# Second attention of a four-layer network: from weights stationary and values moving to values stationary and weights moving

## The chip, the cores and the metric

The kernel runs on one core of one Trainium2 chip. The metric is the device time of one execution in microseconds (us). The four layers (each a spatial mixer and a feed-forward part) run one after another in one launch.

## The reference, cut to what matters

The input x is 4 x 56 x 56 x 64, float32. The change touches the spatial mixer of the third layer, attention in shifted windows: the image is normed over its 64 channels, rolled by 3 pixels in both directions, cut into 8 x 8 windows of 7 x 7 = 49 pixels, and in each window, for each of 8 heads of 8 channels:

```python
S = (q * 8 ** -0.5) @ k.T + rel_pos_table[index] + mask   # 49 x 49, mask 0 or -100
A = softmax(S, axis=-1)
o = A @ v                                                 # 49 x 8
y = concat(o over heads) @ proj_weight.T + proj_bias
```

The result is rolled back and added to x. All of it is in float32. There are 4 images, 256 windows and 2048 heads of windows.

## The kernel before, in words

`window_layer` (line 1922) first norms and turns X into `xT` (channels on partitions; partitions 0 to 63 hold images 0 and 1, 64 to 127 images 2 and 3). It then runs 16 iterations (NIT), each one a row of 8 windows of two images at once (the halves h of the partitions). An iteration has two batches (bt 0 and 1) of four windows (WB); batch number nb is 2 x iteration + bt. The eight heads are four groups g by two numbers k, and a group has 32 partitions of its own.

The steps of a batch, with their lines:

- Projection, once an iteration (L2033 TensorE, L2123 ScalarE): eight products of 392 columns give q and k; four PSUM banks (`psQ` = `psM` and `psT`) go round, and ScalarE takes each product out with its bias.
- Scores (L2043): 64 products, q stationary (64 columns), k moving (64 columns, of which 49 are keys), into `psS`, eight tiles of the array at a time (four groups of rows by two of columns).
- Values (L2057): 16 products, x stationary (64 columns), value weights moving, into `psM`; VectorE copies them into `v` (L2197), where a group has 16 channels and 2 columns of ones (VC = 18).
- Softmax: VectorE adds the table (L2201), takes the maximum (L2203) and subtracts it (L2204), each over 2048 elements of a partition (32 rows of 64, 15 of each padding); ScalarE takes the exponential (L2128).
- `turn_and_mix`: for each window four transposes (L2080) into `psT`, a copy to `prT` by ScalarE (L2136), and eight products (L2071) with the 49 queries of `prT` stationary and the 18 columns of `v` moving. The result has queries on partitions; its columns of ones hold the sums. The order is T0, T1, M0, T2, M1, T3, M2, M3 (T transposes, M products).
- `norm`: VectorE takes the reciprocal of 32 sums (L2214) and multiplies (L2218), twice a batch.
- `finish` (L2090): four products turn the result back to channels on partitions, ScalarE copies it with the value bias to `yt` (L2140), and after batch 1 one product with the output weights (L2095) follows, which ScalarE takes into the image `ye` (L2146 to L2149).

A product in float32 is two TensorE instructions, each with a weight load of its own; a transpose is one. The order of each engine is written out by hand, and semaphores join them; each engine works its instructions strictly in that order. TensorE's order in an iteration is:

```python
with pe.Fori(1, NIT) as it:
    scores(it, 0, it * 2)                        # projection first
    values(it, 0, it * 2)
    turn_and_mix(1, it * 2 - 1, it * 2 + 1)
    scores(it, 1, it * 2 + 1)
    finish(it - 1, 1, it * 2 - 1)
    values(it, 1, it * 2 + 1)
    turn_and_mix(0, it * 2, it * 2 + 2)
    finish(it, 0, it * 2)
```

VectorE goes through `front` (value copy and softmax) of batch 0, `norm` of batch 1 of the iteration before, `front` of batch 1, `norm` of batch 0. ScalarE goes through the projection, `back` of batch 1 (copies of `prT`, then `yt`), the output, the exponential of batch 0, `back` of batch 0, the exponential of batch 1. GpSimd clears tiles at the start and then cuts each row of windows into `xw` (L2010 to L2013) as soon as the values of the row before are made. SyncE issues the 15 loads at the start.

## Time and profile before

| | us |
|---|---|
| time, median of 3 runs | 4352.68 (4346.39 to 4363.07) |
| the profiled execution, its own time | 4356.93 |
| its span | 4355.2 |
| TensorE busy | 3033.1 (70%) |
| VectorE busy | 2381.2 (55%) |
| ScalarE busy | 1371.1 (31%) |

In the profile PE is TensorE's products, PEld its weight loads, DVE is VectorE, ACT ScalarE, POOL GpSimd, SP SyncE. The second attention lies between 2520 and 3250 us of the span; its iterations are alike, so one of them is read closely. A matmul's record lasts longer than the array is taken by it, since records overlap; the distance of starts is what counts. The granted clock is a share of 2.4 GHz: 1.00 is 2.4 GHz and 0.50 is 1.2 GHz.

### The profile page before, as it was taken

What the parts mean: (1) busy time and instruction counts of PE and PEld (TensorE: products, weight loads), DVE (VectorE), ACT (ScalarE), POOL (GpSimd) and SP (SyncE); (2) the same over time, 40 slices, a digit from 0 to 9 for tenths busy, and PEclk for the clock granted to TensorE, in tenths of its full rate; (3) what the DMA queues carried; (4) which work ended last, traced back from release to release, by engine and by line L of the source; (5) the groups of instructions that cost most, each with busy time, mean ns of one, the idle gap of its engine ahead of it and who ended that gap; (6) DMA issues with size and microseconds to landing.
All of it is one profiled execution on the core that took longest, in us unless ns stands there. A gap on an engine that the chain in (4) does not pass through costs nothing. (4 is left out here: it accounts for less than half of the span.)

```text
span 4355.2 us, 55055 instructions
## 1 busy us (share of the span) xinstructions
PE 3033.1 (70%) x17702; PEld 1682.1 (39%) x17703; DVE 2381.2 (55%) x3066; ACT 1371.1 (31%) x1844; POOL 566.6 (13%) x765
## 2 busy tenths in 40 slices
PE   3399999999375430059999368888873437389897
PEld 2144454445264230013333156767661213332222
DVE  4798888887446432036666554434436552355554
ACT  2311111110243210035555223333333411177775
POOL 0000000000000048734555210000000010000000
PEclk8699999999698755579999665555656769599999
DMA  4400000000100281010000100000000000100001
GB/s 88 105 3 4 4 4 2 4 5 5 35 0 0 73 57 29 26 37 28 28 28 28 70 12 0 0 0 0 0 0 8 1 11 0 25 0 0 0 0 29
DMA packets 157146, 81.64 MB, mean 19 GB/s; under 512 B 125956, under 2 KB 146644, under 8 KB 155924
## 3 DMA queue, kind: packets, MB, share of 16 engines
q1 hardware_dynamic: 143636, 66.80, 8.0%
q0 software_dynamic: 13440, 13.99, 1.0%
q8 instruction: 34, 0.56, 0.1%
q14 instruction: 36, 0.29, 0.0%
HBM read 45.90 MB, written 34.84 MB: 19 GB/s over the span
## 5 line engine op out<-in xcount | busy, mean ns | idle before, releaser
L887 PE MATMUL na_psO<-xT,ident 128*128 128x448 f32 x1470 | 608.2, 570 | 64.7 <-DVE xT L697 64.6
L1899 DVE SCALAR_TENSOR_TENSOR gated_hid<-gated_psL,gated_undo,gated_sl 128x512 f32<-128x512 f32 x280 | 210.0, 750 | 412.0 <-ACT gated_sl L1857 406.2
L887 PEld LDWEIGHTS na_psO<-xT,ident 128*128 128x128 f32 x1470 | 292.5, 201 | 358.1 <-issue 265.2
L2864 DVE TENSOR_TENSOR gelu_hid<-gelu_gate,gelu_act 128x896 f32<-128x896 f32 x224 | 244.1, 1092 | 224.0 <-PE gelu_psY L2774 120.5
L693 DVE TENSOR_TENSOR xT<-na_sc,na_v 128x2800 f32<-128x2800 f32 x105 | 322.5, 3072 | 46.0 <-PE na_psO L887 36.1
L2832 ACT ACTIVATE gelu_act<-gelu_psU,gelu_b,gelu_undo 128x896 f32<-128x896 f32 x224 | 245.3, 1098 | 104.8 <-PE gelu_psU L2791 104.7
L1857 ACT ACTIVATE gated_sl<-gated_psU,gated_undo 128x512 f32<-128x512 f32 x280 | 192.4, 687 | 238.3 <-PE gated_psL L1781 237.5
L1731 POOL DMA_INDIRECT gated_y_rows<-gated_yr,gated_to x224 | 215.6, 962 | 215.0 <-DVE gated_yr L1889 161.9
L815 ACT ACTIVATE na_sc<-na_psS 128x392 f32<-128x392 f32 x105 | 52.1, 498 | 576.9 <-PE na_psS L875 576.8
L1781 PE MATMUL gated_psU<-gated_xs,gated_w 128*128 128x512 f16 x672 | 203.8, 385 | 34.0 <-DVE gated_hid L1899 33.2
L1529 POOL DMA_INDIRECT gated_sorted_x<-gated_in_rows,gated_in_seat x196 | 208.0, 1061 | 117.4 <-issue 62.2
L2774 PE MATMUL gelu_psY<-gelu_hid,gelu_w 128*64 128x448 f32 x896 | 216.3, 564 | 4.6 <-DVE gelu_hid L2864 4.6
L2791 PE MATMUL gelu_psU<-gelu_xs,gelu_w 128*128 128x448 f16 x896 | 218.4, 370 | 1.0 <-ACT gelu_act L2832 1.0
L2197 DVE COPY win_v<-win_psM 128x256 f32<-128x256 f32 x64 | 26.8, 425 | 320.8 <-PE win_psM L2057 320.6
L1769 PE MATMUL gated_psX<-gated_ident,gated_xr 128*128 128x128 f16 x224 | 21.8, 220 | 243.5 <-DMA gated_xr<-gated_sorted_x 243.5
L2071 PEld LDWEIGHTS win_psM<-win_v,win_prT 128*49 128x49 f32 x2048 | 170.7, 192 | 31.2 <-issue 20.1
L2071 PE MATMUL win_psM<-win_v,win_prT 128*49 128x18 f32 x2048 | 181.1, 244 | 0.6 <-ACT win_prT L2136 0.6
L1794 PE MATMUL gated_psY<-gated_hid,gated_wd 128*64 128x512 f32 x672 | 180.8, 617 | 0.0
L693 DVE TENSOR_TENSOR na_prod<-na_q,na_k 128x1400 f32 (+1 forms) x105 | 169.7, 1616 | 3.7 <-DVE na_pair L723 1.6
L1781 PE MATMUL gated_psL<-gated_xs,gated_w 128*128 128x512 f16 x560 | 168.0, 382 | 0.0
L875 PE MATMUL na_psS<-na_pair,ident 128*128 128x392 f32 x420 | 159.2, 502 | 0.0
L2791 PEld LDWEIGHTS gelu_psU<-gelu_xs,gelu_w 128*128 128x128 f16 x896 | 74.2, 101 | 198.9 <-issue 82.6
(507 smaller groups left out, 4985.8 us busy)
## 6 DMA issues: line engine op xcount, KB each, us to landing
gated_sorted_x<-gated_in_blank SPq DMA_DIRECT2D x1, 7392.0 KB, 25.2
gated_xr<-gated_sorted_x SPq DMA_DIRECT2D x56, 132.0 KB, 2.1
gated_out_y<-gated_y_rows SPq DMA_DIRECT2D x14, 448.0 KB, 4.9
gated_y_rows<-gated_yr,gated_to POOLq DMA_INDIRECT x224, 2.1
na_rows_o<-na_turned SPq DMA_DIRECT2D x60, 56.0 KB
na_rows_v<-na_qkv_rows SPq DMA_DIRECT2D x14, 224.0 KB, 3.2
xT<-na_rows_v SPq DMA_DIRECT2D x8, 392.0 KB, 15.5
gated_sorted_x<-gated_in_rows,gated_in_seat POOLq DMA_INDIRECT x196, 2.2
```

Source lines behind the costliest of these rows:

```text
L693: nc.vector.tensor_tensor(main, near(slice(E, E + MID), [P, K, n, MID]), slide(far[:, row, :, :]), ALU.mult).then_inc(sem, 1)
L887: last = nc.tensor.matmul(psO[parity][:, 0:HD * W], env.ident[:, :], ring[b][:, l].rearrange("p c j -> p (c j)"), start=(kr == 0 and l == ...
L1529: nc.gpsimd.indirect_dma_start(out=sorted_rows[:, :], out_offset=bass.IndirectOffsetOnAxis(ap=seat[k][:, t:t + 1], axis=0), in_=rows[k][:, ...
L1731: nc.gpsimd.indirect_dma_start(out=y_rows[:, :], out_offset=bass.IndirectOffsetOnAxis(ap=to[k][:, q:q + 1], axis=0), in_=yr[k][:, q, :], i ...
L1781: last = nc.tensor.matmul(ps[:, :], w13[p][:, bass.ds(e, 1), c0:c0 + P].rearrange("p a n -> p (a n)"), xs[k][:, :], start=(p == 0), stop=( ...
L1857: nc.scalar.activation(sl[j % 2][:, :], psU[j % 2][:, :], ACT.Silu, scale=undo1[:, :]).then_inc(s["silu"], 1)
L1899: nc.vector.scalar_tensor_tensor(hid[k][j][:, :], psL[j % 2][:, :], undo3[:, :], sl[j % 2][:, :], ALU.mult, ALU.mult).then_inc(s["prod"], 1)
L2071: last = nc.tensor.matmul(psM[w // 2][0:WN, c0:c0 + VC], prT[w % 2][:, g, h * WP:h * WP + WN], v[bt][h][:, w, g, :], start=True, stop=True)
L2774: last = nc.tensor.matmul(psY[h * C:(h + 1) * C, 0:TC], w2[:, e, j, :], hid[k % 2][:, h, :], start=False, stop=(k % NS == NS - 1))
L2791: last = nc.tensor.matmul(psU[k % 2][:, bank(h)], w1[p][:, e, j * HT:(j + 1) * HT], xs[h][:, cols(t)], start=(p == 0), stop=(p == 1))
L2832: nc.scalar.activation(act_out[k % 2][:, :, :], both(psU[k % 2]), ACT.Gelu, bias=b1[:, e, j:j + 1], scale=undo[:, :]).then_inc(s["gelu"], 1)
L2864: nc.vector.tensor_tensor(hid[k % 2][:, :, :], gate[(t * NE + e) % 2][:, :, :], act_out[k % 2][:, :, :], ALU.mult).then_inc(s["prod"], 1)
```

## The change

Values become stationary and the attention weights moving. In `mix` each product now loads 32 columns of `v` (VC = 32: 16 channels, 2 of ones, 14 of zeros) and moves 49 queries of `prT`; the four groups write four separate groups of 32 partitions of one bank, `psO`, so the result has channels on partitions and queries along the columns (392 for a batch: 2 halves, 4 windows, 49). `finish` goes away. In its place ScalarE copies `psO` to `oT`, one product with a constant matrix `sums` spreads the sums over the channels they belong to (`summing`), VectorE takes the reciprocal of 392 columns, on all 128 partitions, and multiplies 392 columns once, and the output weights (`project_out`) are two products of 392 columns, one for each half, emitted after the `turn_and_mix` of batch 0. The value bias is folded into the output bias at the start.

The keys are packed 49 wide: scores move 49 columns instead of 64, both heads of a window lie together in 98 columns, transposes have 98 columns, and softmax works on 32 rows of 49 elements. For this the values of a window are made at once for both numbers k and both halves: GpSimd writes each window twice into `xw`, one product with 98 stationary columns moves 128, and VectorE multiplies the result by a mask `keep` where it copied before. PSUM banks and the waits that guard them change with it, and so do the clearing and filling of tiles at the start. ScalarE's output now comes after `back` of batch 0.

```diff
-    VC = 18
+    VC = 32
...
+        sums = st.sb("sums", [P, P])
...
+        v = [[st.sb(f"v{bt}{h}", [KEYS, WB, 4, VC]) for h in range(2)] for bt in range(2)]
+        NP = 4 * WB * 2 * WN
+        pr = [st.sb(f"pr{bt}", [P, NP]) for bt in range(2)]
...
+        oT = [st.sb(f"oT{bt}", [P, COLS]) for bt in range(2)]
+        inv = st.sb("inv", [P, COLS])
+        o = st.sb("o", [P, 2, 2, HALF_COLS])
...
+        psV = st.ps("psV", [P, 512])
+        psO = st.ps("psO", [P, 512])
+        psQ = psT + [psV, psO]
...
-                values = [v[bt][h] for bt in range(2) for h in range(2)]
-                for tile in values:
-                    nc.gpsimd.memset(tile[:, :, :, :], 0.0).then_inc(s["cleared"], 1)
...
-                        pool.wait_ge(s["vproj"], ONE + (b * NWIN + wh) * 4)
+                        pool.wait_ge(s["vproj"], ONE + (b * NWIN + wh) * 2)
...
+                        pool.wait_ge(s["split"], ONE + (b * NWIN + wh) * 4 + 3)
+                        nc.gpsimd.nop().then_inc(s["granted"], 1)
+                        nc.gpsimd.tensor_copy(xw[:, :, 1, :], xw[:, :, 0, :]).then_inc(s["split"], 1)
...
+                def project(it, first=False):
...
+                    pe.wait_ge(s["split"], ONE + it * 4 + 3)
+                    for m, (n, k, h) in enumerate(projections):
+                        if m < 2 and not first:
...
+                            pe.wait_ge(s["turn_taken"], ONE + (it * 2 - 1) * WB)
...
+                            pe.wait_ge(s["vtaken"], ONE + it * 4)
+                            pe.wait_ge(s["out_taken"], ONE + (it - 1) * 3)
...
+                            pe.wait_ge(s["inverted"], ONE + it * 2 - 1)
...
+                        pe.wait_ge(s["taken"], ONE + it * 8 + max(m - 3, 0))
+                        nc.tensor.matmul(psQ[m % 4][:, 0:COLS], wqk[:, h, n, k, :], xw[:, :, 0, :], start=True, stop=True).then_inc(s["proj"], 1)
...
+                def scores(bt, nb):
...
                     pe.wait_ge(s["biased"], ONE + nb)
...
-                                    last = nc.tensor.matmul(psS[h * WP:(h + 1) * WP, g, (w * 2 + k) * WP:(w * 2 + k + 1) * WP],
+                                    last = nc.tensor.matmul(psS[h * WP:(h + 1) * WP, g, (w * 2 + k) * WP:(w * 2 + k) * WP + WN],
                                                             qk[0][k][h][r, window(bt * WB + w, WP)],
-                                                            qk[1][k][h][r, window(bt * WB + w, WP)], start=True, stop=True)
...
-                    for h in range(2):
-                        for w in range(WB):
-                            for k in range(2):
-                                last = nc.tensor.matmul(psM[h][k * WP:(k + 1) * WP, w * C:(w + 1) * C],
-                                                        xw[:, window(bt * WB + w, WP)], wv[:, h, k, :], start=True, stop=True)
-                        last.then_inc(s["vproj"], 1)
...
+                def values(bt, nb):
+
+                    pe.wait_ge(s["vtaken"], ONE + nb * 2)
+                    for w in range(WB):
+                        last = nc.tensor.matmul(psV[0:KEYS, w * 2 * C:(w + 1) * 2 * C], xw[:, bt * WB + w].rearrange("p s k -> p (s k)"),
+                                                wv[:, :, :].rearrange("p h c -> p (h c)"), start=True, stop=True)
+                    last.then_inc(s["vproj"], 1)
...
-                    pe.wait_ge(s["vtaken"], ONE + batches * 2)
...
                     def mix(w):
                         pe.wait_ge(s["turn_taken"], ONE + nb * WB + w + 1)
+                        if w == 0:
+
+                            pe.wait_ge(s["vtaken"], ONE + nb * 2 + 2)
+                            pe.wait_ge(s["inverted"], ONE + nb)
                         for h in range(2):
                             for g in range(4):
-                                c0 = (w % 2) * 8 * VC + (h * 4 + g) * VC
-                                last = nc.tensor.matmul(psM[w // 2][0:WN, c0:c0 + VC], prT[w % 2][:, g, h * WP:h * WP + WN],
-                                                        v[bt][h][:, w, g, :], start=True, stop=True)
+                                c0 = (h * WB + w) * WN
+                                last = nc.tensor.matmul(psO[32 * g:32 * (g + 1), c0:c0 + WN], v[bt][h][:, w, g, :],
+                                                        prT[w % 2][:, g, h * WP:h * WP + WN], start=True, stop=True)
                         last.then_inc(s["mixed"], 1)
...
-                            last = nc.tensor.transpose(psT[w % 2][:, g * P:(g + 1) * P], pr[bt][:, g, w].rearrange("p s k -> p (s k)"), env.ident[:, :])
+                            x0 = (g * WB + w) * 2 * WN
+                            last = nc.tensor.transpose(psT[w % 2][0:KEYS, g * P:(g + 1) * P], pr[bt][:, x0:x0 + KEYS], env.ident[:, :])
...
-                def finish(it, bt, nb):
...
+                def summing(bt, nb):
+
+                    pe.wait_ge(s["copied"], ONE + nb + 1)
+                    nc.tensor.matmul(psO[:, 0:COLS], sums[:, :], oT[bt][:, :], start=True, stop=True).then_inc(s["summed"], 1)
...
+                def output(it):
...
+                    pe.wait_ge(s["vtaken"], ONE + it * 4 + 8)
+                    project_out(it)
...
+                def project_out(it):
+                    pe.wait_ge(s["normed"], ONE + it * 2 + 2)
+                    for h in range(2):
+                        last = nc.tensor.matmul(psV[h * C:(h + 1) * C, 0:COLS], wp[:, :], o[:, h].rearrange("p t n -> p (t n)"), start=True, stop=True)
+                    last.then_inc(s["out_ready"], 1)
...
                 with pe.Fori(1, NIT) as it:
-                    scores(it, 0, it * 2)
-                    values(it, 0, it * 2)
-                    turn_and_mix(1, it * 2 - 1, it * 2 + 1)
-                    scores(it, 1, it * 2 + 1)
-                    finish(it - 1, 1, it * 2 - 1)
-                    values(it, 1, it * 2 + 1)
-                    turn_and_mix(0, it * 2, it * 2 + 2)
-                    finish(it, 0, it * 2)
-                turn_and_mix(1, 2 * NIT - 1, 2 * NIT)
-                finish(NIT - 1, 1, 2 * NIT - 1)
+                    project(it)
+                    scores(0, it * 2)
+
+                    pe.wait_ge(s["split"], ONE + it * 4 + 4)
+                    values(0, it * 2)
+                    turn_and_mix(1, it * 2 - 1)
+                    scores(1, it * 2 + 1)
+                    summing(1, it * 2 - 1)
+                    values(1, it * 2 + 1)
+                    turn_and_mix(0, it * 2)
+                    output(it - 1)
+                    summing(0, it * 2)
+                turn_and_mix(1, 2 * NIT - 1)
+                summing(1, 2 * NIT - 1)
+
+                pe.wait_ge(s["out_taken"], ONE + (NIT - 1) * 3)
+                project_out(NIT - 1)
...
-                def back(it, bt, nb):
...
-                    act.wait_ge(s["back"], ONE + nb + 1)
-
-                    act.wait_ge(s["out_ready"], ONE + it)
-                    nc.scalar.activation(yt[:, bt * WB * WN:(bt + 1) * WB * WN], psT[0][:, 0:WB * WN], ACT.Identity, bias=bv[:, :]).then_inc(s["back_taken"], 1)
...
+                    act.wait_ge(s["mixed"], ONE + (nb + 1) * WB)
...
+                        act.wait_ge(s["normed"], ONE + nb - 1)
+                    nc.scalar.activation(oT[bt][:, :], psO[:, 0:COLS], ACT.Copy).then_inc(s["copied"], 1)
...
                     if last:
-                        back(it - 1, 1, it * 2 - 1)
+                        back(1, it * 2 - 1, first=isinstance(it, int) and it == 1)
+                    exps(0, it * 2)
+                    back(0, it * 2, first=last is None)
+                    if last:
                         output(it - 1, *last)
-                    exps(0, it * 2)
-                    back(it, 0, it * 2)
                     exps(1, it * 2 + 1)
...
+                for bt in range(2):
+                    for h in range(2):
+                        nc.vector.tensor_copy(v[bt][h][:, :, :, :], keep[:, :, :].unsqueeze(1).to_broadcast([KEYS, WB, 4, VC])).then_inc(s["filled"], 1)
+                dve.wait_ge(s["spread"], ONE + 1)
+                tt(bp[:, :], psV[:, 0:1], bp[:, :], ALU.add).then_inc(s["folded"], 1)
...
-                        nc.vector.tensor_copy(v[bt][h][:, :, :, 0:16], psM[h][:, 0:WB * C].rearrange("p (w g x) -> p w g x", w=WB, g=4)).then_inc(s["vtaken"], 1)
+                        tt(v[bt][h][:, :, :, 0:16], vs[:, :, h].rearrange("p w (g x) -> p w g x", g=4),
+                           keep[:, :, 0:16].unsqueeze(1).to_broadcast([KEYS, WB, 4, 16]), ALU.mult).then_inc(s["vtaken"], 1)
...
-                    tt(pr[bt][:, :, :, :, :].rearrange("p g w s k -> p g (w s k)"), psS[:, :, :], t, ALU.add).then_inc(s["biased"], 1)
...
+                    tt(pr[bt][:, 0:NP].rearrange("p (g x k) -> p g x k", g=4, k=WN), psS[:, :, :].rearrange("p g (x k) -> p g x k", k=WP)[:, :, :, 0:WN],
+                       t, ALU.add).then_inc(s["biased"], 1)
...
-                def norm(nb):
...
-                        ch.done(nc.vector.reciprocal(rec[:, 2 * w2:2 * w2 + 2].rearrange("p w h g s -> p (w h g) s"),
-                                                     pv[:, :, :, :, 16:18].rearrange("p w h g x -> p (w h g) x")))
...
+                def norm(bt, nb):
+
+                    dve.wait_ge(s["summed"], ONE + nb + 1)
...
+                    nc.vector.reciprocal(inv[:, :], psO[:, 0:COLS]).then_inc(s["inverted"], 1)
+                    dve.wait_ge(s["inverted"], ONE + nb + 1)
+                    tt(o[:, :, bt], oT[bt][:, :].rearrange("p (h n) -> p h n", h=2), inv[:, :].rearrange("p (h n) -> p h n", h=2), ALU.mult)\
+                        .then_inc(s["normed"], 1)
...
                     if not first:
-                        norm(it * 2 - 1)
-                    front(1, it * 2 + 1, kind)
-                    norm(it * 2)
+                        norm(1, it * 2 - 1)
+                    front(1, it * 2 + 1, kind, first)
+                    norm(0, it * 2)
...
+    out["win_sums"] = sums.reshape(P, P)
```

## Rows read from the trace of the kernel before

**Rows 1.** The page: span and busy time of the engines.

```profile
span 4355.2 us, 55055 instructions
PE 3033.1 (70%) x17702; PEld 1682.1 (39%) x17703; DVE 2381.2 (55%) x3066; ACT 1371.1 (31%) x1844; POOL 566.6 (13%) x765
```

**Rows 2.** Projections in `psM`: shortest, median, longest ns, first and last start in us.

```profile
L2033 PE MATMUL win_psM<-win_xw,win_wqk x128: 492/851/1017, 2537.1 to 3192.4; 128*128 128x392 f32 x128
```

**Rows 3.** Stretches: busy us of PE, PEld, DVE, ACT, POOL, granted clock, DMA.

```profile
2695.00:2740.00 45.00, 39.71 (x519) 31.88 (x518) 19.37 (x31) 14.82 (x23) 0.79 (x3) 0.58 0.00 0
2838.90:2842.10 3.20, 3.20 (x5) 1.82 (x6) 0.00 (x0) 2.33 (x3) 0.00 (x0) 0.50 0.00 0
2842.20:2848.90 6.70, 5.95 (x160) 3.98 (x160) 0.00 (x0) 3.81 (x7) 0.00 (x0) 1.00 0.00 0
3055.00:3100.00 45.00, 35.77 (x525) 27.32 (x526) 18.90 (x32) 16.95 (x26) 0.79 (x3) 0.73 0.00 0
```

**Rows 4.** TensorE in order of time, one iteration: start, length, line, tiles, instructions.

```profile
2802.32 1.59 PE L2043 MATMUL win_psS<-win_k,win_q 8*64 8x64 f32 x128 [0.75 <-ACT win_k L2123]
...
2805.74 1.97 PE L2080 MATMUL win_psT<-ident,win_pr 128*128 128x128 f32 x8 [0.52 <-DVE win_v L2197]
2807.64 1.52 PE L2071 MATMUL win_psM<-win_v,win_prT 128*49 128x18 f32 x16
2809.09 1.12 PE L2080 MATMUL win_psT<-ident,win_pr 128*128 128x128 f32 x4
2810.13 1.52 PE L2071 MATMUL win_psM<-win_v,win_prT 128*49 128x18 f32 x16
...
2812.63 2.85 PE L2071 MATMUL win_psM<-win_v,win_prT 128*49 128x18 f32 x32
2815.41 2.27 PE L2043 MATMUL win_psS<-win_k,win_q 8*64 8x64 f32 x128
2817.61 1.94 PE L2090 MATMUL win_psT<-ident,win_o 49*128 49x49 f32 x8
2820.06 1.67 PE L2095 MATMUL win_psM<-win_yt,win_wp 128*128 128x392 f32 x2 [0.52 <-ACT win_yt L2140]
2822.92 1.97 PE L2057 MATMUL win_psM<-win_wv,win_xw 128*64 128x64 f32 x32 [1.19 <-ACT win_ye L2149]
2825.43 1.97 PE L2080 MATMUL win_psT<-ident,win_pr 128*128 128x128 f32 x8 [0.53 <-DVE win_v L2197]
...
2838.88 2.98 PE L2033 MATMUL win_psM<-win_xw,win_wqk 128*128 128x392 f32 x4 [0.70 <-ACT win_yt L2140]
...
2846.76 1.59 PE L2043 MATMUL win_psS<-win_k,win_q 8*64 8x64 f32 x128 [0.75 <-ACT win_k L2123]
```

**Rows 5.** ScalarE in order of time, the same iteration.

```profile
2806.97 0.60 ACT L2136 ACTIVATE win_prT<-win_psT 128x512 f32<-128x512 f32 x1 [4.78 <-PE win_psT L2080]
...
2810.24 0.60 ACT L2136 ACTIVATE win_prT<-win_psT 128x512 f32<-128x512 f32 x1 [1.90 <-PE win_psT L2080]
...
2822.75 1.92 ACT L2128 ACTIVATE win_pr<-win_pr 128x2048 f32<-128x2048 f32 x1
```

**Rows 6.** Two pairs of products of 64 columns, in another layer, at full clock.

```profile
4202.20 0.97 PE L2774 MATMUL gelu_psY<-gelu_hid,gelu_w 128*64 128x448 f32 x4
```

**Rows 7.** Groups of equal shape: count, busy us, mean ns of one, idle before.

```profile
L815 ACT ACTIVATE na_sc<-na_psS 128x392 f32<-128x392 f32 x105 | 52.1, 498 | 576.9 <-PE na_psS L875 576.8
...
L756 DVE TENSOR_TENSOR na_o<-na_psO,na_z 128x448 f32<-128x448 f32 x15 | 9.4, 624 | 0.5
...
L175 DVE RECIPROCAL win_norm_rstd<-win_norm_std 128x98 f32<-128x98 f32 x1 | 0.8, 766 | 0.4 <-ACT win_norm_std L202 0.4
```

**Rows 8.** VectorE in order of time, the same iteration.

```profile
2805.61 2.28 DVE L2201 TENSOR_TENSOR win_pr<-win_psS,win_table 128x2048 f32<-128x2048 f32 x1
...
2812.45 0.34 DVE L2214 RECIPROCAL win_rec<-win_psM 49x32 f32<-49x32 f32 x1
```

**Rows 9.** GpSimd in order of time, before the first iteration.

```profile
2525.57 1.18 POOL L1993 MEMSET win_v<- 128x288 f32 x4
```

More of the change, by code:

```diff
@@ L1945, in window_layer @@
-        mask = st.sb("mask", [P, 2, 2, WB, WP])
-        table = st.sb("table", [P, 2, 2, 4, WB, 2, WP])
-        qk = [[[st.sb(f"{n}{k}{h}", [P, NWIN * WN + 16]) for h in range(2)] for k in range(2)] for n in "qk"]
-        v = [[st.sb(f"v{bt}{h}", [P, WB, 4, VC]) for h in range(2)] for bt in range(2)]
-        pr = [st.sb(f"pr{bt}", [P, 4, WB, 2, WP]) for bt in range(2)]
+        sums = st.sb("sums", [P, P])
+        pos = st.sb("pos", [P, 4, 2, WN])
+        mask = st.sb("mask", [P, 2, 2, WB, WN])
@@ L2061, in turn_and_mix @@
-                def turn_and_mix(bt, nb, batches):
+                def values(bt, nb):
[4 more added lines that the diff above has]
+                    last.then_inc(s["vproj"], 1)
+                def turn_and_mix(bt, nb, first=False):
@@ L2084, in turn_and_mix @@
                     mix(WB - 1)
-                def finish(it, bt, nb):
-                    pe.wait_ge(s["normed"], ONE + (nb + 1) * WB)
-                    for w in range(WB):
-                        last = nc.tensor.matmul(psT[0][:, w * WN:(w + 1) * WN], o[:, w].rearrange("p h s g d -> p (h s g d)"),
-                                                env.ident[0:WN, 0:WN], start=True, stop=True)
-                    last.then_inc(s["back"], 1)
-                    if bt == 1:
-                        pe.wait_ge(s["back_taken"], ONE + it * 2 + 2)
-                        nc.tensor.matmul(psM[0][:, 0:NWIN * WN], wp[:, :], yt[:, :], start=True, stop=True).then_inc(s["out_ready"], 1)
@@ L2097, in _ @@
-                scores(0, 0, 0, first=True)
-                values(0, 0, 0)
-                scores(0, 1, 1)
-                values(0, 1, 1)
-                turn_and_mix(0, 0, 2)
-                finish(0, 0, 0)
-                with pe.Fori(1, NIT) as it:
-                    scores(it, 0, it * 2)
-                    values(it, 0, it * 2)
-                    turn_and_mix(1, it * 2 - 1, it * 2 + 1)
-                    scores(it, 1, it * 2 + 1)
-                    finish(it - 1, 1, it * 2 - 1)
-                    values(it, 1, it * 2 + 1)
-                    turn_and_mix(0, it * 2, it * 2 + 2)
-                    finish(it, 0, it * 2)
@@ new lines, in _ @@
+                for h in range(2):
+                    last = nc.tensor.matmul(psV[h * C:(h + 1) * C, 0:1], wp[:, :], bv[:, :], start=True, stop=True)
+                last.then_inc(s["spread"], 1)
+                project(0, first=True)
+                scores(0, 0)
+                pe.wait_ge(s["split"], ONE + 4)
+                values(0, 0)
+                scores(1, 1)
+                values(1, 1)
+                turn_and_mix(0, 0)
+                summing(0, 0)
+                with pe.Fori(1, NIT) as it:
+                    project(it)
[9 more added lines that the diff above has]
+                    summing(0, it * 2)
@@ L2128, in exps, with back @@
                     nc.scalar.activation(prv[bt], prv[bt], ACT.Exp).then_inc(s["exped"], 1)
-                def back(it, bt, nb):
+                def back(bt, nb, first=False):
                     for w in range(WB):
@@ L3000, in layouts @@
     out["win_bqk"] = bqk.reshape(P, 2, 2)
-    wv = np.zeros((C, 2, 4, 2, 8), np.float32)
-    for k in range(2):
-        wv[:, k, :, k] = qkv[2 * C:].reshape(2, 4, 8, C)[k].transpose(2, 0, 1)
-    out["win_wv"] = wv.reshape(C, 2, C)
-    out["win_bv"] = qkv_b[2 * C:].reshape(C, 1)
-    out["win_wpT"] = np.ascontiguousarray(out.pop("L2_conv_proj_weight").T)
+    out["win_wv"] = np.ascontiguousarray(qkv[2 * C:].reshape(2, 4, 8, C).transpose(3, 1, 0, 2)).reshape(C, C)
+    bv = np.zeros((4, 32), np.float32)
+    wp = np.zeros((4, 32, C), np.float32)
+    keep = np.zeros((2, WN, 4, 32), np.float32)
+    wpT = out.pop("L2_conv_proj_weight").T.reshape(2, 4, 8, C)
+    sums = np.zeros((4, 32, 4, 32), np.float32)
+    for k in range(2):
+        bv[:, k * 8:(k + 1) * 8] = qkv_b[2 * C:].reshape(2, 4, 8)[k]
+        wp[:, k * 8:(k + 1) * 8] = wpT[k]
+        keep[k, :, :, k * 8:(k + 1) * 8] = 1.0
+        keep[k, :, :, 16 + k] = 1.0
+    for g in range(4):
+        sums[g, 16, g, 0:8] = sums[g, 17, g, 8:16] = sums[g, 16, g, 16:] = 1.0
+    out["win_bv"] = bv.reshape(P, 1)
+    out["win_wpT"] = wp.reshape(P, C)
+    out["win_keep"] = keep.reshape(2 * WN, 4, 32)
+    out["win_sums"] = sums.reshape(P, P)
     out["win_pos"], out["win_mask"] = window_tables(out.pop("L2_conv_rel_pos_table"))
```

120 lines of the change are left out of this document (49 added, 71 removed).

## The prediction

> **What bounds the kernel now.** The page [rows 1] shows TensorE as the busiest engine, but a share over the whole span says nothing of one layer. I next read the stretches [rows 3]: in a normal 45 us of this layer TensorE is busy for 39.71, VectorE for 19.37, ScalarE for 14.82 and GpSimd for 0.79. So TensorE's own order sets the end here, and a step off TensorE is worth nothing unless it makes TensorE wait. The order of time on TensorE [rows 4] then gives the iteration: scores of batch 0 start at 2802.32 and again at 2846.76, so it takes 44.4 us. All 16 are not quite alike: between the first and last projection product in `psM` lie 655 us [rows 2]; these are 15 iterations and a part of one projection (7.88 us at most, below), 43.2 to 43.7 each.
>
> What the 44.4 us hold [rows 4]: projection 7.88 (2838.88 to 2846.76); `turn_and_mix` 9.67 (2805.74 to 2815.41), twice; from the scores of batch 1 to the values of batch 1 7.51 (2815.41 to 2822.92), where `finish` and the output product stand; values of batch 1 to the next transposes 2.51, with 0.53 of waiting for VectorE's copy; from the end of the second `turn_and_mix` (2825.43 + 9.67 = 2835.10) to the projection 3.78, again `finish`.
>
> The clock [rows 3]: 0.50 (1.2 GHz) in the first 3.2 us of the projection, 1.00 (2.4 GHz) in the next 6.7, after the long products had run; the mean is 0.58. I keep this pattern for the sum.
>
> **The mix, the main term.** 16 instructions of 49 stationary and 18 moving columns make a window; 32 of them take 2.85 us and 16 take 1.52, so one costs 0.083, and a window 15 x 0.083 = 1.25 from first to last start, 0.20 ahead of the next transposes (2807.64 to 2809.09 is 1.45) [rows 4]. Transposes, with 128 stationary and 128 moving columns, cost (1.97 - 1.12) / 4 = 0.213. Both are some 1.7 ns a stationary column, and 18 moving columns hide under the load. After the change an instruction loads 32 columns (0.053 at 1.7 ns, an estimate) and moves 49. Moving has its price from the long products: two of 392 columns take 1.67 us and four 2.98, so 0.66 for 392 [rows 4], of which 49 are 0.082; the second of a kind starts 0.81 after the first (1.67 less a record of 0.85 [rows 2]), a late load included. So 0.082 each, no better than now, if the four column groups take turns; their overlap decides. Scores run 128 instructions in 2.27 us, 0.018 each, over eight tiles [rows 4]. Nearer is another layer's pair of products on two tiles of 64 columns, two instructions each: all four take 0.97 us [rows 6], where 448 moving columns at full clock are 0.66 x 448 / 392 / 2 = 0.38. Strictly in turn the last would start at 1.13; if only the second instruction of one tile met the first of the next, at 0.75. A record is no shorter than its 0.38, so the last started at 0.59 or before: tiles of columns run beside each other, each through both its instructions. With four tiles a window takes four places of 0.082: 0.31 from first to last start with a late first load. The bounds are 0.31 (full overlap) and 1.25 (none); I take 0.31, by rows 6.
>
> The Trainium skill speaks against that. "TensorE: Matmul & The Clock Gate", in Part 3 on packing small matmuls, says that matmuls start and end strictly in program order. By it a window would be rival B's, and the sum 33 us higher. The 0.97 us of rows 6 speak against it, though a record does not tell which program instruction it is.
>
> `turn_and_mix` now [rows 4]: T0 and T1 1.90; M0 1.45 until T2; T2 1.04 until M1; M1 and T3 likewise; M2, M3. Transposes move 128 columns of the identity as before, so 98 stationary columns save nothing. New, with 0.31 + 0.20 for a window: 1.90 + 0.51 + 1.04 + 0.51 = 3.96 to T3. Then ScalarE's copy is late next: it starts 1.15 after its transposes (2809.09 to 2810.24), takes 0.60, and a product follows 0.07 later (2807.57 to 2807.64) [rows 4, 5]. M3 so starts 1.82 after T3, and 0.51 later all is over: 6.29 instead of 9.67, **3.38 saved, twice**.
>
> **The other steps of an iteration.**
> Batch 1: scores keep their 64 stationary columns and 128 instructions; 2.20 (2815.41 to 2817.61), saving bounded by 0 and a quarter, taken 0. `finish`, its waits and the output go; `summing` is two instructions of 392 columns, 0.81 + 0.66, and 0.10 to change shape: 2.20 + 1.57 = 3.77 against 7.51, **3.74 saved**. Its input is ready: mixing ends, ScalarE copies 392 columns in 0.50 [rows 7] while the scores run.
> Values: eight instructions of 128 moving columns, 0.213 each by the transposes, 1.87 with a first load, and the transposes no longer wait for VectorE: **0.64 saved** after batch 1; after batch 0 the wait of 0.52 goes, the clock there being mixed, **0.55**.
> End of batch 0: two halves of the output side by side (0.81 + 0.66 + 0.10) and `summing` (0.81 + 0.66): 3.04 against 3.78, **0.74 saved**. The copy before `summing` lies beside the output.
> Projection and first scores: 0 saved; 7.88 is partly ScalarE's pace. Projection product 3 now waits for the reciprocal of batch 0: six instructions ahead of it take some 3.7 us at today's clock (0.81 + 4 x 0.66 + 0.33), and the reciprocal ends 0.2 + 2.65 after the first starts; uncovered, at full clock throughout, it would cost up to 0.9.
> Together 2 x 3.38 + 3.74 + 0.64 + 0.55 + 0.74 = **12.4 us; the iteration takes 32.0**.
>
> **What must stay hidden.** The reciprocal is the dear addition. 32 columns take 0.34 and 98 take 0.766 [rows 7, 8], 6.4 ns a column, so 392 take 2.65; before it was 0.68 a batch. The multiplication of 392 lies under 0.62 [rows 7]. Softmax's three steps go from 2.28 [rows 8] to 1.78 each (2048 to 1568 elements at 1.04 ns, from 2.28 and the 0.624 of 448 [rows 7, 8]) and the exponential from 1.92 to 1.52 [rows 5] (0.82 ns by the copies of 392 and 512 [rows 5, 7]). These gains count nothing: TensorE covers them. Queued behind the reciprocal on VectorE is `front` of batch 1, and behind that the exponential and then the next projection's evictions on ScalarE. `summing` of batch 1 starts at 32.0 less what follows it (1.57 + 1.87 + 6.29 + 3.04), 19.2 from the projection's start; it is done at 20.9, the reciprocal at 23.6, the multiplication at 24.2, `front` (two value steps of 256 elements, 0.42 each by the slope above, three of 1.78) at 30.4. The output product ends at 30.6, ScalarE takes it out in 1.2 (as the wait ahead of the values at 2822.92 shows [rows 4]), and the exponential is done at 33.3. The first eviction of the next projection is due at 32.0 + 1.7 = 33.7. This cover is 0.4 us; the mix of batch 0, which waits for the same reciprocal, starts at 24.5 and has 0.9. GpSimd's fourth copy, like the three that fill 0.79 us of 45 [rows 3], starts with the values' end, some 9 us ahead of its use.
>
> **Outside the loop.** The first iteration has one `turn_and_mix` only: 5 saved (between 3 and 8). At the start GpSimd's clearing of `v` goes, 1.18 [rows 9] and the ones after it, and then the loads bind: 2 (0 to 3). The end: 1 (-2 to 3). Fills of `v` replace shorter table steps on VectorE, beside the projection: 0. The SyncE queue still has 15 loads; four more semaphores cost tenths. Two stretches of extra clock (0.73) [rows 3] already saved TensorE 3.9 us each; I take 7 back.
>
> **Sum.** 15 x 12.4 + 5 + 2 + 1 - 7 = 187. The profiled execution took 4356.93 (span 4355.2 [rows 1]), 4.2 above the median of 4352.68; 4356.9 - 187 - 4.2 = **4166**, 4.3% less.
>
> **The rivals.**
> A, more clock (0.13): denser long products could bring 1.00 more often. For: rows 3, where 0.73 instead of 0.58 over 45 us took 3.9 us off TensorE. Against: the 0.4 us of cover on ScalarE returns most of it in some places. 2 to 3.9 us an iteration: 4107 to 4136, say 4120.
> B, half the overlap (0.12): the second instruction of a product holds up the next group, or two groups at most run at once. A window takes 8 x 0.082 = 0.66; the copy hides it in M2, so 3 x 0.35 x 2 = 2.1 an iteration, 4199.
> C, none (0.08): 1.25; `turn_and_mix` stays at 9.67 and 6.8 comes back, 15.5 times: 4271. This is also the case that the change does not do what it is meant to; the packing by itself then bought nothing.
> D, slower (0.03): each change of column group empties the array, and no load hides. Price: 16 x (0.053 + 0.082) + 8 x 0.09 (M to T costs 0.20 where two products lie 0.083 apart [rows 4]; the 0.11 rounded down) = 2.9 a window, 10 a `turn_and_mix`, 20 an iteration: 4166 + 310 = 4476. It turns slower from a window of 0.31 + 12.4 / 8 = 1.9. Against: rows 6. The Trainium skill ("TensorEngine Tiling (Array Packing)", Key Properties) has the drain at a change of tiling mode, not of tile; by that D would not occur and 4166 stand.
>
> **Numbers.** The forecast has 0.64, its own range 4135 to 4188 by the terms outside the loop and the value terms. The range 4100 to 4225 takes in A and B and leaves out C, D and some overshoot. Faster by over 0.5% (22 us, about what a measurement of this kernel can tell from no change) are all but D and part of C's tail: 0.95; same 0.02; slower 0.03.
>
> **What would show it.** Scores of batch 0 some 32 us apart; 16 mix instructions in 0.3 us plus one record (B 0.66, C 1.25); `turn_and_mix` 6.3 long with M3 waiting for ScalarE; a reciprocal of 2.65; no wait for it before projection product 3; ScalarE's exponential of batch 1 ending just ahead of the first eviction. It is wrong if iterations keep over 36 us, or if a wait for VectorE or ScalarE stands before the projection in each.

## The result and the profile after

The changed kernel takes 4091.3 us, the median of four runs (4089.3 to 4096.8), against 4351.6 for the kernel before in as many: a ratio of 0.940, with a 95% interval of 0.9385 to 0.9418. The forecast was 4166 with a range from 4100; the time lies 75 us under the one and 9 under the other. The profiled execution took 4091.33. The page, to be read beside [rows 1]:

```profile
span 4089.5 us, 52893 instructions
PE 2773.0 (68%) x16778; PEld 1430.1 (35%) x16779; DVE 2370.8 (58%) x2815; ACT 1355.4 (33%) x1844; POOL 572.4 (14%) x767
```

VectorE and ScalarE are as busy as before in all; TensorE lost 260 us. The span lost 265.7, and it went in the layer: from projection to projection an iteration takes 27.3 us in the mean of the third to the sixteenth, where it took 43.9. The first fifteen together lost 245.2; the last iteration and what follows it 18.8, the start 1.6.

TensorE in order of time, one iteration of 28.07 us (from 2803.44 to 2831.51), for [rows 4]:

```profile
2803.44 1.50 PE L2042 MATMUL win_psT<-win_xw,win_wqk 128*128 128x392 f32 x4
2804.78 0.83 PE L2042 MATMUL win_psV<-win_xw,win_wqk 128*128 128x392 f32 x2
2808.05 1.24 PE L2042 MATMUL win_psO<-win_xw,win_wqk 128*128 128x392 f32 x2 [2.44 <-DVE win_inv L2248]
2809.08 2.82 PE L2042 MATMUL win_psT<-win_xw,win_wqk 128*128 128x392 f32 x4
...
2814.08 1.54 PE L2053 MATMUL win_psS<-win_k,win_q 8*64 8x49 f32 x128 [0.75 <-ACT win_k L2148]
2815.55 1.12 PE L2062 MATMUL win_psV<-win_wv,win_xw 128*98 128x128 f32 x8
2816.50 1.03 PE L2087 MATMUL win_psT<-ident,win_pr 128*98 128x128 f32 x8
2818.05 0.38 PE L2079 MATMUL win_psO<-win_prT,win_v 98*32 98x49 f32 x16 [0.52 <-ACT win_prT L2161]
2818.37 0.64 PE L2087 MATMUL win_psT<-ident,win_pr 128*98 128x128 f32 x4
...
2820.58 0.38 PE L2079 MATMUL win_psO<-win_prT,win_v 98*32 98x49 f32 x16 [0.38 <-ACT win_prT L2161]
2820.89 1.64 PE L2053 MATMUL win_psS<-win_k,win_q 8*64 8x49 f32 x128
2822.46 1.67 PE L2096 MATMUL win_psO<-win_oT,win_sums 128*128 128x392 f32 x2
2823.93 1.86 PE L2062 MATMUL win_psV<-win_wv,win_xw 128*98 128x128 f32 x8
2825.63 1.04 PE L2087 MATMUL win_psT<-ident,win_pr 128*98 128x128 f32 x8
...
2829.93 0.88 PE L2106 MATMUL win_psV<-win_o,win_wp 128*64 128x392 f32 x4
2830.74 0.93 PE L2096 MATMUL win_psO<-win_oT,win_sums 128*128 128x392 f32 x2
2831.51 0.83 PE L2042 MATMUL win_psT<-win_xw,win_wqk 128*128 128x392 f32 x2
```

A window's sixteen mixes take 0.38 (1.52 before). Four transposes take 0.64, not 1.12: TensorE runs at 2.4 GHz here. And before projection product 3 stands a wait of 2.44 us for the reciprocal, which the prediction had held covered.

The clock by stretches (columns as in [rows 3]): the middle of the layer, then parts of this iteration.

```profile
2660.00:2930.00 270.00, 219.60 (x4415) 147.19 (x4413) 179.62 (x139) 136.57 (x229) 13.73 (x40) 0.91 0.00 0
2808.60:2811.90 3.30, 3.30 (x7) 1.70 (x6) 0.00 (x0) 1.17 (x2) 0.00 (x0) 0.50 0.00 0
2812.00:2822.10 10.10, 8.46 (x337) 6.55 (x340) 5.21 (x5) 4.47 (x8) 0.00 (x0) 1.00 0.00 0
2822.20:2825.60 3.40, 3.40 (x34) 2.63 (x21) 2.15 (x2) 1.51 (x1) 0.00 (x0) 0.50 0.00 0
```

The mean is 0.91 where it was 0.58 [rows 3]: the pattern is turned over, mostly 1.00 with short stretches of 0.50, the first of them right behind the wait.

VectorE in order of time, from the same iteration into the next (the first and the last reciprocal are those of batch 0, the second that of batch 1):

```profile
2803.68 1.79 DVE L2240 TENSOR_TENSOR win_pr<-win_pr,win_mx 128x1568 f32<-128x1568 f32 x1
2805.39 2.60 DVE L2248 RECIPROCAL win_inv<-win_psO 128x392 f32<-128x392 f32 x1
2808.03 0.57 DVE L2250 TENSOR_TENSOR win_o<-win_oT,win_inv 128x392 f32<-128x392 f32 x1
2816.82 0.76 DVE L2231 TENSOR_TENSOR win_v<-win_psV,win_keep 98x256 f32<-98x256 f32 x2 [8.22 <-PE win_psV L2062]
2817.49 1.78 DVE L2236 TENSOR_TENSOR win_pr<-win_psS,win_table 128x1568 f32<-128x1568 f32 x1
...
2824.17 2.61 DVE L2248 RECIPROCAL win_inv<-win_psO 128x392 f32<-128x392 f32 x1 [1.25 <-PE win_psO L2096]
...
2833.31 2.60 DVE L2248 RECIPROCAL win_inv<-win_psO 128x392 f32<-128x392 f32 x1
```

It idles 8.22 us and yet is late: the reciprocal of batch 0 is queued behind the whole `front` of batch 1, and that behind the reciprocal of batch 1. TensorE waits for it at product 3, VectorE then waits for the values that follow the projection, and so round. **The iteration is no longer TensorE's order of work but a ring through both engines.**

### The profile page after: what moved, and what is told of

It reads as the page before. It is cut to its first block and busy times, and to the rows that moved or that the text cites. A ratio compares the mean times of both kernels' runs of the same rounds, so it can differ in the third digit from the quotient of the medians.

```text
span 4089.5 us, 52893 instructions
## 1 busy us (share of the span) xinstructions
PE 2773.0 (68%) x16778; PEld 1430.1 (35%) x16779; DVE 2370.8 (58%) x2815; ACT 1355.4 (33%) x1844; POOL 572.4 (14%) x767
## 5 line engine op out<-in xcount | busy, mean ns | idle before, releaser
L1841 ACT ACTIVATE gated_xs<-gated_psX 128x512 f16<-128x512 f16 x56 | 33.0, 588 | 314.6 <-PE gated_psX L1769 314.6
L1781 PEld LDWEIGHTS gated_psU<-gated_xs,gated_w 128*128 x672 | 49.7, 97 | 198.8 <-issue 197.8
```

Source lines behind the costliest of these rows:

```text
L1781: last = nc.tensor.matmul(ps[:, :], w13[p][:, bass.ds(e, 1), c0:c0 + P].rearrange("p a n -> p (a n)"), xs[k][:, :], start=(p == 0), stop=( ...
```

## The experiments

A column tile is here a group of 32 partitions of `psO`, of which the mix has four; an eviction is ScalarE's copy of a projection product out of its bank. "Iteration" and "clock" are means from the first product of the third iteration to that of the sixteenth, each from one trace. Times are of one run each, except before, after and e6 with four, so where they differ by under some 15 us the iterations are compared instead. The kernel before took 4335 to 4354 beside the experiments.

| kernel | iteration us | clock | time us |
|---|---|---|---|
| before | 43.93 | 0.60 | 4351.6 |
| e1, e2: 4, 12 long products added to it | 46.75, 44.76 | 0.60, 0.80 | 4394.7, 4367.6 |
| e14, e10: its mix moves 49, 72 columns | 37.58, 38.65 | 0.77, 0.81 | 4248.0, 4268.5 |
| after | 27.26 | 0.92 | 4091.3 |
| e13: its mix moves 18 columns | 27.10 | 0.90 | 4087.3 |
| e4: mix order swapped | 27.08 | 0.93 | 4090.3 |
| e8: mixes on one tile | 27.25 | 0.98 | 4090.2 |
| e9: mixes in three pieces | 27.66 | 0.98 | 4112.1 |
| e15: both of these | 35.30 | 0.91 | 4225.2 |
| e3: three banks | 26.44 | 0.92 | 4078.8 |
| e5: exponential late | 27.13 | 0.92 | 4092.8 |
| e6: both of these | 23.88 | 0.92 | 4041.1 |
| e7: short reciprocal | 23.45 | 0.93 | 4032.4 |
| e11: more on VectorE | 29.91 | 0.86 | 4122.7 |
| e12: e6 on one tile | 25.63 | 1.00 | 4070.0 |

**Where the clock came from.** e1 and e2 put long products whose result is not used around `finish` of the kernel before, n = 1 and 3, four times an iteration:

```diff
+    for _ in range(n):
+        nc.tensor.matmul(psT[1][:, 0:392], env.ones[:, :], env.xT[:, 0:392], start=True, stop=True)
```

> The kernel before with four long products more in each iteration (one ahead of finish and one behind it, in each batch), written to a free bank that nobody reads. Theory (what was missing in the prediction is the clock: long products in place of waits keep TensorE at 2.4 GHz): more work, yet a granted clock above 0.65 in this layer where it was 0.58, and an iteration of 41 to 44 us instead of 44.4; time 4290 to 4350. Rival (the clock does not follow; the rest of the gain came from TensorE terms that I had sized too high): clock 0.58, the added products cost what they cover no wait with, iteration 45 to 48, time 4365 to 4410.

> The kernel before with twelve long products more in each iteration (three ahead of finish and three behind it), read by nobody. Theory: clock at 0.8 or above, so that the 12 products at some 0.66 us each and the waits they cover are nearly paid by the faster rest: iteration 42 to 47, time 4310 to 4400. Rival: clock 0.58 to 0.65, 12 products at 1.3 us less 4 us of covered waits, iteration 54 to 57, time 4500 to 4550.

Four products only cost their time, the rival's numbers: the clock stayed at 0.60. With twelve it rose to 0.80, and twelve products more cost 0.8 us an iteration by the table, or 2.0 by the time (4367.6 against 4335.0 beside it, over 16); with four it is 2.8 or 3.7. e10 and e14 move more columns of the values in each old mix (n = 72 and 49 for 18); the values get a spare row so that the view stays inside them:

```diff
-  psM[w // 2][0:WN, c0:c0 + VC], prT[...], v[bt][h][:, w, g, :]
+  psM[w // 2][0:WN, c0:c0 + n], prT[...], v_flat[:, (w * 4 + g) * VC:(w * 4 + g) * VC + n]
```

> The kernel before with 72 columns of values moved in each mix where 18 are needed (the other 54 land where the next mix writes over them), so as many mixes behind as many weight loads, with four times the columns. At 1.2 GHz this makes a window's mixes about 0.4 us longer, 3.2 us an iteration. Theory (a mix that moves few columns behind its weight load is what kept the clock down): the granted clock in the layer rises from 0.60 to 0.8 or more, and the iteration gets no longer in spite of four times the columns: 40 to 44 us, 4290 to 4355. Rival (the clock doesn't go by the mixes' shape): clock 0.56 to 0.65, iteration 46 to 48, 4380 to 4415.

> The kernel before with 49 columns moved in each mix where 18 are needed, as many as the changed kernel moves (the others land where a later mix writes over them). Theory (the columns that the mix moves bring the clock): granted clock in the layer 0.75 or more, iteration 37.5 to 41 us, 4250 to 4305. Rival (49 are not enough, the rest of the change must come to it): clock 0.65 or less, iteration 43.5 to 46, 4330 to 4385.

Both end below the theory's lower time, the largest surprise of the study: useless columns make the old kernel 70 and 102 us faster than the runs of the kernel before beside them (4338.7 and 4349.5). TensorE of e14, by stretch and in order of time, beside [rows 3, 4]:

```profile
2660.00:2930.00 270.00, 228.81 (x3724) 180.02 (x3707) 132.82 (x216) 106.86 (x166) 5.62 (x22) 0.77 0.00 0
```

```profile
2803.54 1.57 PE L2071 MATMUL win_psM<-win_v,win_prT 128*49 128x49 f32 x16
...
2807.51 0.66 PE L2080 MATMUL win_psT<-ident,win_pr 128*128 128x128 f32 x4
2808.10 1.69 PE L2071 MATMUL win_psM<-win_v,win_prT 128*49 128x49 f32 x32
```

At 1.2 GHz a window of the wider mixes takes 1.57, against 1.52 with 18 columns; at 2.4 GHz 32 of them take 1.69 for 2.85, and all else follows. e13 asks the same of the new kernel from the other side (`c0:c0 + 18` and 18 queries in the new mix; the rest of the mix is left out). e9 and e15 split its 49 queries into pieces of 17, 16 and 16, e15 on one column tile:

```diff
+  for a, e in ((0, 17), (17, 33), (33, 49)):
+      nc.tensor.matmul(psO[32 * g:32 * (g + 1), c0 + a:c0 + e], v[bt][h][:, w, g, :], prT[...][:, g, h * WP + a:h * WP + e], ...)
```

> The changed kernel with 18 of the 49 queries moved in each mix (the rest of the mix is left out, and the sums go over all rows). Theory (the columns that the mix moves bring the clock): the granted clock in the layer falls from 0.92 to 0.75 or less, iteration 27 to 30 us, so no shorter for the work left out, 4085 to 4140. Rival (the rest of the change brings it, longer products and fewer waits): the clock stays at 0.88 or more, iteration 26.3 to 27.4, 4072 to 4093.

> The changed kernel with the 49 queries of each mix moved in three pieces of 17, 16 and 16 columns, so three times as many mixes, the same columns in all. Theory (the clock rose because the mixes no longer move a few columns behind each weight load): the granted clock in the layer falls from 0.92 to 0.75 or less, iteration 29 us or more, 4119 or more. Rival (the clock goes by TensorE's waits, not by the mixes' shape): the clock stays at 0.9 or more, iteration 27 to 28.5, 4088 to 4112.

> The changed kernel with the mixes of all four groups in one column tile, each in three pieces of 17, 16 and 16 columns (three quarters of the mix are overwritten, the sums go over all rows): 48 weight loads of 32 columns one after the other in a window, with few columns behind each. Alone, one tile gave a clock of 0.98 and pieces on four tiles gave 0.98. Theory (a long stretch of loads in turn with few columns behind each holds the clock down): granted clock in the layer 0.75 or less, a window 1.3 us or more, iteration 33 us or more, 4180 or more. Rival (such a stretch doesn't lower the clock; the other parts of the change hold it up): clock 0.9 or more, a window 1.2 to 1.5 us, iteration 30 to 33, 4130 to 4180.

The theory that the mix's columns bring the clock holds in the old kernel and fell in the new: with 18 columns (e13) or in pieces (e9) the clock stays at 0.90 and 0.98. e15 is as its rival had it on the clock (0.91 in the mean) and as its theory had it on the window (1.66 us), the iteration and the time, so its forecasts decide nothing. In four of its thirteen iterations the clock falls within a `turn_and_mix` and stays down for some 13.5 us while TensorE is busy throughout, as in the rows below. In the other nine the same mixes run at 1.00, and the clock is down for 3.4 us at a time at most; so it is in e8 and e9, which have one of the two edits each.

```profile
2809.50:2823.10 13.60, 11.95 (x239) 8.55 (x238) 6.97 (x6) 6.92 (x12) 0.00 (x0) 1.00 0.00 0
2823.20:2836.70 13.50, 13.50 (x266) 12.26 (x264) 4.08 (x2) 2.49 (x3) 0.29 (x1) 0.50 0.00 0
```

So weight loads in turn with few columns behind each went with a low clock in a busy TensorE in some iterations, and with the full clock in most. That such loads held the kernel before at 0.58, and that the change ended it by loading four tiles side by side, is argued from e10, e14 and these four stretches, not shown: which part of the change raised the clock stays open.

**What sets the iteration now.** e3 runs the projection over three banks without `psO`, so that no product waits for the reciprocal; e5 moves ScalarE's exponential of batch 1 behind the next projection's evictions; e6 does both.

```diff
-  psQ = psT + [psV, psO]
+  psQ = psT + [psV]
-  if m == 3 and not first:
-      pe.wait_ge(s["inverted"], ONE + it * 2 - 1)
...
   project(it)
   if last:
+      exps(1, it * 2 - 1)
...
-  exps(1, it * 2 + 1)
```

> The kernel after with three banks for the projection instead of four, psO left out, so that product 3 no longer waits for the reciprocal of batch 0. Theory (an iteration is now set by a chain over VectorE's reciprocal, this wait of 2.3 to 2.4 us and ScalarE's evictions, not by TensorE): the wait goes, ScalarE's exponential is late next; iteration from 27.3 to 25 to 26, time 4050 to 4075. Rival (TensorE's own work sets the iteration and the wait only fills what would be idle anyway): iteration 27 to 27.5, time 4085 to 4095.

> The changed kernel with ScalarE's exponential of batch 1 moved behind the eight evictions of the next projection; nothing else. Theory (projection product 3 waits for the reciprocal of batch 0, which ends last there; the exponential ends 1 us ahead of it): little is to be had by the order alone, the wait of 2.3 to 2.4 us before product 3 stays, iteration 26.8 to 27.3 us, 4083 to 4093. Rival (the order on ScalarE alone is what holds TensorE in the projection): the wait shrinks to under 1 us, iteration 25 to 25.8, 4055 to 4068.

> Three banks for the projection, so that no product waits for the reciprocal, and the exponential of batch 1 behind the evictions. Theory (after the change each iteration is held by two waits side by side at the same place, the reciprocal and ScalarE's evictions behind the exponential; only both together free it): iteration 24 to 25.5 us, no wait over 1 us in the projection, granted clock in the layer 0.93 or more, 4039 to 4064. Rival (the iteration is bounded by VectorE's order or by TensorE's own work by now): as with the three banks alone, iteration 26.2 to 26.7, 4074 to 4084.

Alone e5 brought nothing, as the theory had it, and e3 0.8 us: between the forecasts, because the next wait stood right behind the first. In e3 the eviction that a product needs is queued behind the exponential; TensorE and ScalarE there:

```profile
2826.55 2.81 PE L2038 MATMUL win_psT<-win_xw,win_wqk 128*128 128x392 f32 x4 [1.96 <-ACT win_q L2144]
```

```profile
2824.51 1.51 ACT L2149 ACTIVATE win_pr<-win_pr 128x1568 f32<-128x1568 f32 x1 [1.64 <-DVE win_pr L2236]
2825.92 1.05 ACT L2144 ACTIVATE win_q<-win_psT,win_bqk 128x392 f32<-128x392 f32 x2
```

Together they brought 3.4, over three times the sum of the two, to an iteration just under the theory's 24. **e6 beats both kernels: 4041.1 us (4040.2 to 4042.8, four runs), 0.9295 of the kernel before (0.9277 to 0.9313).** Its clock is no higher than that of the changed kernel, 0.92 where 0.93 had been expected, so the clock is not what e6 gained. e7 takes the reciprocal of 56 columns for 392 (most of the output is not divided), and e11 adds three additions of 392 to each `front`, the price of rows 64 wide:

```diff
-  nc.vector.reciprocal(inv[:, :], psO[:, 0:COLS])
+  nc.vector.reciprocal(inv[:, 0:56], psO[:, 0:56])
```

```diff
+  for _ in range(3):
+      ch.done(tt(spare[:, :, :, :], keep2, keep2, ALU.add))
```

> The changed kernel with the reciprocal over 56 of its 392 columns (the others keep a one, so most of the output is not divided). Theory (the reciprocal, 2.60 us, lies on the chain twice an iteration): it takes some 0.4 to 0.5 us, the wait before product 3 falls to what the exponential ahead of the evictions leaves (1 us or less), iteration 24.3 to 25.6, 4045 to 4065. Rival (the exponential ahead of the evictions holds TensorE anyway, as with three banks): iteration 26.2 to 26.7, 4074 to 4084, with waits for ScalarE in the projection.

> The changed kernel with three more additions of 392 columns on VectorE in each front, ahead of the maximum, about 0.5 us each and as much in all as the 64-wide rows cost it (1.5 us a front, 3 us an iteration); their result is not used. It prices the packing of the keys. Theory (after the change the chain over VectorE, reciprocal to front of batch 1 to reciprocal, sets the iteration): at least the front on that chain comes through whole, 1.5 to 3 us an iteration more, 28.8 to 30.3, 4115 to 4142. Rival (VectorE has 8 us of idle time in each iteration and takes it there): iteration 27.0 to 27.6, 4086 to 4098.

Groups of VectorE in e7 and e11, then the product that waits in e11:

```profile
L2249 DVE RECIPROCAL win_inv<-win_psO 128x56 f32<-128x56 f32 x24 | 12.1, 505 | 17.2 <-PE win_psO L2096 17.2
```

```profile
L2243 DVE TENSOR_TENSOR win_spare<-win_table 128x392 f32<-128x392 f32 x54 | 30.6, 567 | 1.8
```

```profile
2825.42 0.94 PE L2043 MATMUL win_psO<-win_xw,win_wqk 128*128 128x392 f32 x2 [3.87 <-DVE win_inv L2253]
```

Two reciprocals shorter by 2.10 each give 3.8 us an iteration back: both lie on the ring almost whole, more than the theory had allowed (its 24.3 was too high). In e11, 3.4 us of additions an iteration cost 2.65, and the wait at product 3 grows to 3.7 to 3.9 in six iterations (it is 1.03 in four). The clock is 0.86 there, so part of the 2.65 may be the clock's. VectorE's 8 us of idle time hide little of it.

**Whether the four tiles overlap, and what it is worth.** e4 swaps the loops over g and h in the mix, so that four instructions of one tile stand in a row; e8 and e12 put all mixes on one tile (`psO[0:32, ...]`; three quarters of the mix are overwritten), e12 in the kernel of e6.

> The kernel after with the loops of the mix exchanged: both halves of a group one after another, then the next group, so that four instructions in a row go to one column tile. Theory (each column tile takes its instructions in its own order, the others do not stand behind it): a window's 16 instructions still start within 0.16 to 0.25 us, iteration within 0.5 of 27.3, time 4088 to 4100. Rival (starts follow program order): a window takes 13 places of 0.041, 0.53, the copies of ScalarE hide one of four; 0.8 to 2.2 us an iteration more, time 4103 to 4127.

> The changed kernel with the mixes of all four groups of heads in one column tile (partitions 0 to 31) and a matrix of ones for the sums: as many mixes of the same size, on one tile, one after the other; three quarters of the mix are overwritten. Theory (the four column tiles of a window run fully beside each other, 0.16 to 0.17 us from first to last start at 2.4 GHz): a window takes four times that, 0.6 to 0.7 us, 0.4 to 0.5 us more in eight windows of an iteration, some of it under the waits for ScalarE's copies: iteration 28.8 to 30.5, 4115 to 4145. Rival (the tiles share TensorE and only the issue is seen to overlap): window 0.16 to 0.3, iteration 27 to 27.6, 4086 to 4098.

> The kernel with three banks and the late exponential, and all mixes on one column tile as in the run before it (three quarters of the mix are overwritten, and the sums are of those rows). There the 0.47 us that each window took longer were hidden. Theory (they were hidden in the wait for the reciprocal alone, and that wait is gone here but for 0.97 us and a few 0.4 us): of 3.8 us an iteration 1.5 to 3 come through, iteration 25.4 to 26.9, 4065 to 4090. Rival (TensorE is off the chain here too): iteration 23.6 to 24.4, 4036 to 4050.

Swapped, a window takes 0.40 for 0.38 and the kernel the same: the tiles do not wait for one another's instructions in the order written. On one tile of e8:

```profile
2825.07 0.85 PE L2079 MATMUL win_psO<-win_prT,win_v 98*32 98x49 f32 x16 [1.04 <-DVE win_inv L2248]
```

That is 0.47 more a window, as expected of four tiles in turn, so the overlap is real. But eight such windows, 3.8 us, left the iteration of e8 as it was, against my theory: the wait for the reciprocal shrank (0.98 instead of 2.4), and the clock rose to 0.98. With that wait gone, in e12, 1.75 of the 3.8 come through (25.63 - 23.88), as expected.

## Why the prediction was wrong, by its own steps

Its terms beside the iteration shown above:

| stretch | forecast | measured |
|---|---|---|
| projection to scores of batch 0 | 7.88 | 10.64 |
| scores to transposes | 2.87 | 2.42 |
| `turn_and_mix`, batch 1 | 6.29 | 4.39 |
| scores and `summing`, batch 1 | 3.77 | 3.04 |
| values of batch 1 | 1.87 | 1.70 |
| `turn_and_mix`, batch 0 | 6.29 | 4.30 |
| output, `summing` | 3.04 | 1.58 |
| sum | 32.0 | 28.07 |

**The step that failed is the clock: "I keep this pattern for the sum."** The six lower terms, all priced mostly at 1.2 GHz, came out 6.7 us shorter with the clock at 1.00 in most of them. At the clock that they were priced at, the terms of the mix were right. The first iteration of the changed kernel has a `turn_and_mix` at 0.50:

```profile
2554.00:2559.30 5.30, 5.30 (x64) 3.87 (x64) 4.98 (x3) 2.12 (x4) 0.55 (x2) 0.50 0.02 3
```

```profile
2553.98 1.95 PE L2087 MATMUL win_psT<-ident,win_pr 128*98 128x128 f32 x8 [1.07 <-ACT win_pr L2153]
2555.85 0.56 PE L2079 MATMUL win_psO<-win_prT,win_v 98*32 98x49 f32 x16
2556.34 1.09 PE L2087 MATMUL win_psT<-ident,win_pr 128*98 128x128 f32 x4
2557.36 0.56 PE L2079 MATMUL win_psO<-win_prT,win_v 98*32 98x49 f32 x16
```

From start to start that is 1.87 for T0 and T1 (forecast 1.90), 0.49 for a window's mixes (0.51) and 1.02 for T2 (1.04). Rival A named the clock, for a cause (denser long products) that the runs leave open, but took its price, 2 to 3.9 us an iteration, from one stretch at 0.73, and gave it 0.13. The old kernel's own clock was no constant of the layer but a product of its instructions: e14 raises it by the mix's columns alone, and is worth 6.4 us an iteration.

**The second miss went the other way.** Projection product 3 does wait, 2.3 to 2.4 us in most iterations. The prediction allowed 0.9 "uncovered, at full clock throughout"; that has the reciprocal start 0.2 into the projection, when `summing` is done. It starts 1.95 into it (2805.39 - 2803.44), as `front` of batch 1 stands ahead of it in VectorE's queue and ends only then (2803.68 + 1.79 = 2805.47, less the overlap of records). The prediction had that `front` done at 30.4 of 32.0, 1.6 ahead of the projection, with TensorE at the lower clock; TensorE came earlier by the first error, and VectorE's chain did not: from the reciprocal of batch 1 to the end of that `front` it took 9.1 (2824.17 to 2833.31), forecast 9.5 (20.9 to 30.4). So the first error made the second. Its own sign, "no wait for it before projection product 3", came out wrong. So did the 0.4 us of cover on ScalarE: the exponential of batch 1 ends at 2807.02, 3.6 into the projection, with the evictions behind it.

```profile
2805.51 1.51 ACT L2153 ACTIVATE win_pr<-win_pr 128x1568 f32<-128x1568 f32 x1 [1.62 <-DVE win_pr L2240]
2806.93 1.05 ACT L2148 ACTIVATE win_q<-win_psT,win_bqk 128x392 f32<-128x392 f32 x2
```

Net of the two, iterations are 4.7 us shorter than forecast (32.0 - 27.3), 71 us over the 15 of the sum, nearly all of the 75 from 4166 to 4091.

**What held.** The full overlap of the column tiles (rivals B and C fell; e4, e8). The Trainium skill ("TensorE: Matmul & The Clock Gate", Part 3) has matmuls start and end strictly in program order. In e4 a window with four instructions of a tile in a row starts its sixteen within 0.20 us, where one tile in e8 needs 0.64 (0.85 less a record of 0.21): for tiles of columns the measurement decides against the rule. M3 waits for ScalarE's copy (0.38 above). The reciprocal took 2.60 (forecast 2.65), the softmax steps 1.78 to 1.79 (1.78), the exponential 1.51 (1.52). No price for changing tiles is seen: rival D's 2.9 us a window, priced at 1.2 GHz, stand against 0.56 at that clock. The Trainium skill ("TensorEngine Tiling (Array Packing)", Key Properties) has a drain at a change of tiling mode, not of tile. For the tile the trace agrees with it; what a change of mode costs, no run here shows. The first iteration saved 8.0 (5, 3 to 8 forecast) and the start 1.6 (2). "These gains count nothing: TensorE covers them", said of the packed softmax, was wrong by e11: the packing takes 3.0 us an iteration off VectorE (six steps of 2.28 to 1.78), and at e11's rate of 2.65 for 3.4 these are worth some 2.3 once VectorE is in the ring, an estimate.

## What to carry to other kernels

Where a profile shows a busy TensorE at a low granted clock, don't carry that clock into a changed kernel: price each term at both levels and let the range hold the faster one whole. At the faster price, look again at every wait held to be covered, above all for what is queued ahead of the releasing instruction on its own engine. And where two waits stand one behind the other, as in e3 and e5, removing either brings little; only both together tell what they cost.

## What the runs showed that was not expected

TensorE ran mostly at the lower of its levels in the kernel before while it was busy 39.71 of 45 us [rows 3], and sped up when its mixes moved more columns: 49 columns for 18 in each old mix took the mean clock from 0.60 to 0.77 and 6.4 us off the iteration. The reciprocal of 392 columns costs 2.60 us where a multiplication of as many takes 0.57. Pieces of 17 columns on four tiles are cheap: 48 in a window take 0.96 us in e9, while 48 on one tile take 1.66 in e15.
